# Expert stage of a transformer layer: row loads on two queues, deeper buffers, three PSUM banks per layer

## The diff under test

Odd tiles' rows beyond the first six are loaded by ScalarE's DMA queue, the others by SyncE's. The row at which a tile begins is now one whole word per tile (`block_row`), where two tiles shared a packed word. The row slots go from six to eight (`LR`), the expert slots from six to eight (`EX`), the transposed rows from three to four (`TR`), the hidden slots from three to five (`HR`). In PSUM both halves of layer 1's output share one bank and rotate over three, and layer 2's output rotates over three. Layer 2, the bias and the send of a tile come one tile step later in each engine's order (s-5, s-6, s-6 in place of s-4, s-5, s-5). In the attention stage the second of a step's scatters is issued after `part_l`, and in the steps t = 16 to 19 it moves from unit 3 to unit 4, behind the variance work of that unit. The residual matmul of the third chunk from the end is issued after the last bias. The diff, with the smaller declarations left out:

```diff
     assert E * PIECES <= P
-    HR = 3
+    LR = 8
+    EX = 8
+    TR = 4
+    HR = 5
     YR = 10
     EXPERT_BITS = 4
-    BLOCK_BITS = 10
     assert E <= 1 << EXPERT_BITS and EXPERT_BITS * XR <= 24
     assert 17 * (E - 1) < 1 << 8 and REGION // P == 33
-    assert REGION % P == 0 and E * (REGION // P) < 1 << BLOCK_BITS and XR % 2 == 0
+    assert REGION % P == 0 and E * REGION < 1 << 24 and XR % 2 == 0
     def on(s):
...
         esum = sb("esum", [P, NT])
         wgt = sb("wgt", [P, NT, 2])
-        assert PIECE <= XR + YR
-        tile_rows = sb("tile_rows", [P, XR + YR, ROW])
-        rows = tile_rows[:, 0:XR]
-        y_rows = tile_rows[:, XR:XR + YR]
+        assert PIECE <= LR + YR and EX * SIZE <= NP * 3 * T
+        tile_rows = sb("tile_rows", [P, LR + YR, ROW])
+        rows = tile_rows[:, 0:LR]
+        y_rows = tile_rows[:, LR:LR + YR]
         pad = tile_rows[:, 0:PIECE]
-        rows_t = sb("rows_t", [P, HR, P])
-        expert_now = probs[:, :, :].rearrange("p n q -> p (n q)")[:, 0:XR * SIZE].rearrange("p (s n) -> p s n", s=XR)
+        rows_t = sb("rows_t", [P, TR, P])
+        expert_now = probs[:, :, :].rearrange("p n q -> p (n q)")[:, 0:EX * SIZE].rearrange("p (s n) -> p s n", s=EX)
         hT = sb("hT", [P, HR, FC, P])
         got = [stack[:, :, :, :].rearrange("p r h q -> p (r h q)").bitcast(F32)[:, 0:NT * D].rearrange(
...
         top_i = M[0][:, T + TT * E:T + TT * E + TT * 8].bitcast(U32).rearrange("p (i k) -> p i k", i=TT)
-        hidden = [S[i // FC][:, (i % FC) * 512:(i % FC) * 512 + P] for i in range(2 * FC)]
+        hidden = (S[0][:, 0:FC * P], S[0][:, 512:512 + FC * P], S[1][:, 0:FC * P])
+        result = (S[1][:, 512:512 + D], M[0][:, 0:D], M[1][:, 0:D])
         wqk_in = sem("wqk_in")
...
         def scatters(t, u):
-            return {3: (0,), 4: (1,), 5: (2,), 6: (3,)}.get(u, ()) if t >= B + 4 else {2: (0,), 3: (1,), 4: (2,), 5: (3,)}.get(u, ())
+            if t >= B + 4:
+                return {3: (0,), 4: (1,), 5: (2,), 6: (3,)}.get(u, ())
+            if t >= B:
+                return {2: (0,), 4: (1,), 5: (2,), 6: (3,)}.get(u, ())
+            return {2: (0,), 3: (1,), 4: (2,), 5: (3,)}.get(u, ())
         def experts_of(eng, turn):
             return eng.value_load(expert_word[0:1, bass.ds(turn, 1)], min_val=0, max_val=(1 << EXPERT_BITS * XR) - 1)
...
             run(sp, body)
-            sp.wait_ge(words_done, 2)
-            def blocks_of(i):
-                return sp.value_load(block_word[0:1, bass.ds(i, 1)], min_val=0, max_val=(1 << 2 * BLOCK_BITS) - 1)
-            first_blocks = [blocks_of(i) for i in range(XR // 2)]
-            blocks = [0]
+            sp.wait_ge(words_done, 1)
+            def first_row(s):
+                return sp.value_load(block_row[0:1, bass.ds(s, 1)]).with_bounds(min_val=0, max_val=E * REGION)
+            first_rows = [first_row(s) for s in range(XR)]
             def load_rows(s, q, turn):
-                if is_tile(s):
-                    if q % 2 == 0:
-                        blocks[0] = first_blocks[s // 2] if s < XR else blocks_of(turn * (XR // 2) + q // 2)
-                    n = (blocks[0] >> BLOCK_BITS * (q % 2)) & ((1 << BLOCK_BITS) - 1)
-                    n = n.with_bounds(min_val=0, max_val=E * (REGION // P))
+                if is_tile(s) and (s % 2 == 0 or s < XR):
+                    n = first_rows[s] if s < XR else first_row(s)
                     if s == 0:
                         for i in range(R):
                             sp.wait_ge(scattered[i], 16 * 2 * TT * len(range(i, B, R)))
                         sp.wait_ge(padded, 16)
                         sp.wait_ge(pieces_sent, 16)
-                    wait_apart(sp, rows_turned, s - XR + 1, ids_copied)
-                    sp.dma_start(rows[:, q], sorted_rows[bass.ds(n * P, P)]).then_inc(rows_in[q], 16)
+                    wait_apart(sp, ids_copied, s - LR + 1)
+                    sp.dma_start(rows[:, s % LR], sorted_rows[bass.ds(n, P)]).then_inc(rows_in[s % LR], 16)
             run_tiles(sp, load_rows)
...
                         pool.tensor_scalar(var_eps[:, :], moments[:, :, 1], EPS, None, ALU.add).then_inc(var_done, 1)
                         pool.wait_ge(var_done, t - 4)
                         pool.tensor_tensor(rstd[:, :], var_eps[:, :], minus_half[:, 0:TT], ALU.pow).then_inc(rstd_done, 1)
+                    if u == (0 if early(t) else 3) and on(t):
+                        if t >= R:
+                            pool.wait_ge(stacked[r], stack_count(t - R))
+                        pool.wait_ge(m_split, t + 1)
+                        pool.tensor_tensor(part_l[:, r], rest[:, :, :], part_m[:, r], ALU.subtract).then_inc(l_split, 1)
                     for n in scatters(t, u) if on(t - 6) else ():
                         q = (r - 6) % R
                             pool.wait_ge(iotas, 6)
                             pool.indirect_dma_start(sorted_rows, bass.IndirectOffsetOnAxis(ap=pad_at[0:E * PIECES, 0:1], axis=0),
                                                     pad[0:E * PIECES].rearrange("p j d -> p (j d)"), None).then_inc(pieces_sent, 16)
-                    if u == (0 if early(t) else 3) and on(t):
-                        if t >= R:
-                            pool.wait_ge(stacked[r], stack_count(t - R))
-                        pool.wait_ge(m_split, t + 1)
-                        pool.tensor_tensor(part_l[:, r], rest[:, :, :], part_m[:, r], ALU.subtract).then_inc(l_split, 1)
                     if u == 3 and t == 0:
                         zero_keys(range(2, R))
                     if u == 3 and t == 1:
...
             run(pool, body)
             def send(s, q, turn):
-                if is_tile(s - 5):
-                    slot = (s - 5) % YR
-                    pool.wait_ge(y_biased, s - 4)
+                if is_tile(s - 6):
+                    slot = (s - 6) % YR
+                    pool.wait_ge(y_biased, s - 5)
                     pool.indirect_dma_start(results, bass.IndirectOffsetOnAxis(ap=y_rows[:, slot, D:ROW].bitcast(U32), axis=0),
                                             y_rows[:, slot, 0:D], None, bounds_check=2 * N - 1, oob_is_err=False).then_inc(sent[slot], 16)
...
             act.wait_ge(wt, 1)
             act.activation(exp2[:, :], diff[:, :], ACT.Exp).then_inc(exp2_done, 1)
-            act.activation(warm[:, :], minus_half[:, 0:1], ACT.Gelu).then_inc(warmed, 1)
+            act.activation(warm[:, :], minus_half[:, 0:1], ACT.Gelu)
+            act.wait_ge(words_done, 1)
             def layers(s, q, turn):
                 if is_tile(s):
                     act.wait_ge(rows_turned, s + 1)
-                    after(act, h_ready, FC * (s - HR + 1))
-                    act.copy(rows_t[:, s % HR], (G, O)[s % 2][:, 0:P]).then_inc(rows_copied, 1)
+                    after(act, h_ready, FC * (s - TR + 1))
+                    act.copy(rows_t[:, s % TR], (G, O)[s % 2][:, 0:P]).then_inc(rows_copied, 1)
                 if is_tile(s - 2):
                     after(act, layer2_done, s - 2 - HR + 1)
+                    act.wait_ge(h_ready, FC * (s - 1))
                     for f in range(FC):
-                        act.wait_ge(h_ready, FC * (s - 2) + f + 1)
-                        act.activation(hT[:, (s - 2) % HR, f], hidden[s % 2 * FC + f], ACT.Gelu,
-                                       bias=expert_now[:, (s - 2) % XR, AT_B1 + f:AT_B1 + f + 1]).then_inc(gelu_done, 1)
+                        act.activation(hT[:, (s - 2) % HR, f], hidden[(s - 2) % 3][:, f * P:f * P + P], ACT.Gelu,
+                                       bias=expert_now[:, (s - 2) % EX, AT_B1 + f:AT_B1 + f + 1]).then_inc(gelu_done, 1)
+                if (s + XR) % 2 and is_tile(s + XR):
+                    ahead = s + XR
+                    n = act.value_load(block_row[0:1, bass.ds(ahead, 1)]).with_bounds(min_val=0, max_val=E * REGION)
+                    wait_apart(act, ids_copied, ahead - LR + 1)
+                    act.dma_start(rows[:, ahead % LR], sorted_rows[bass.ds(n, P)]).then_inc(rows_in[ahead % LR], 16)
                 n = s - XR
                 if n == 0:
                     act.wait_ge(wt, 4)
...
             dve.tensor_tensor(expert_part[:, :].rearrange("p (i q) -> p i q", q=XR),
                               G[0:1, 0:LISTED].rearrange("p (i q) -> p i q", q=XR),
                               expert_unit[:, None, :].broadcast_to([1, LISTED // XR, XR]), ALU.mult).then_inc(tile_parts, 1)
-            dve.scalar_tensor_tensor(out=block_part[:, :].rearrange("p (i q) -> p i q", q=2),
-                                     in0=G[0:1, P:P + LISTED].rearrange("p (i q) -> p i q", q=2), scalar=float(E * (REGION // P)),
-                                     in1=block_unit[:, None, :].broadcast_to([1, LISTED // 2, 2]),
-                                     op0=ALU.min, op1=ALU.mult).then_inc(tile_parts, 1)
-            dve.wait_ge(tile_parts, 2)
```

(62 more changed lines are left out.)

## What the kernel has to compute

```python
x = layernorm(x + attention_block(x))        # attention_block ends with its own layer norm
probs = softmax(x @ gate_w.T)                # 14 experts
top2_p, top2_i = top_k(probs, 2)
w = top2_p / max(top2_p.sum(-1), 1e-10)
hh = gelu(einsum('nd,edf->nef', x, w1) + b1)         # exact
all_out = einsum('nef,efd->ned', hh, w2) + b2
moe = w[:, 0:1] * all_out[n, top2_i[:, 0]] + w[:, 1:2] * all_out[n, top2_i[:, 1]]
x = layernorm(x + clip(x + moe, -100, 100))
```

## The kernel as it stood

| | before |
|---|---|
| median of 3 runs | 459.53 us |
| the profiled execution, its time | 456.33 us |
| span of the profile | 454.6 us |
| TensorE (PE) busy | 355.2 us, 78% |
| VectorE (DVE) busy | 309.5 us, 68% |
| ScalarE (ACT) busy | 280.8 us, 62% |
| GpSimd (POOL) busy | 301.8 us, 66% |
| result sends, 77 (POOL) | 79.2 us busy, mean 1029 ns, 33.4 us idle before them |
| row scatters, 64 (POOL) | 65.6 us busy, mean 1025 ns |
| expert copies, 77 (DVE) | 46.6 us busy, mean 606 ns |
| row loads, 77 (SP queue) | 1.9 us from issue to landing, 64.5 KB each |

### One profiled run, no edit

How to read it: one execution, slowest core, us unless ns; L and a number is a source line. 1 busy time by engine, 2 the same in 40 slices (tenths; PEclk the granted TensorE clock), 3 DMA queues, 4 the chain that set the end, 5 groups by cost and what they waited for, 6 DMA issues and landing times. The chain is left out here.

```text
span 454.6 us, 12846 instructions
## 1 busy us (share of the span) xinstructions
PE 355.2 (78%) x4156; PEld 256.6 (56%) x4156; DVE 309.5 (68%) x963; ACT 280.8 (62%) x685; POOL 301.8 (66%) x480
## 2 busy tenths in 40 slices
PE   6457898989898998899888874317998898887860
PEld 4234555556556565565555543207997788774860
DVE  6745667897788779777967745354775676650496
ACT  2115667677867776776757673216997898770064
POOL 7411446777877787788777688752777777775281
PEclk9558999999999999999989999557999999998895
DMA  4422233443343434443321130033333333320853
GB/s 131 122 65 68 78 98 87 117 109 107 106 128 104 108 98 122 114 114 100 103 85 46 40 69 18 23 118 81 102 102 97 91 105 95 100 63 10 257 174 116
DMA packets 72974, 44.02 MB, mean 97 GB/s; under 512 B 13233, under 2 KB 68931, under 8 KB 72796
## 3 DMA queue, kind: packets, MB, share of 16 engines
q1 hardware_dynamic: 66650, 33.11, 27.5%
q0 software_dynamic: 4640, 9.36, 6.2%
q10 hardware_dynamic: 1618, 0.73, 0.7%
HBM read 18.54 MB, written 12.36 MB: 68 GB/s over the span
## 5 line engine op out<-in xcount | busy, mean ns | idle before, releaser
L1014 DVE TENSOR_REDUCE row_max<-M 128x4 f32<-128x1024 f32 (+1 forms) x96 | 117.1, 1219 | 30.6 <-PE M L1339 29.4
L775 ACT ACTIVATE probs<-S 128x768 f32<-128x768 f32 x128 | 102.5, 816 | 42.7 <-PE S L1308 28.4
L730 POOL DMA_INDIRECT results<-tile_rows x77 | 79.2, 1029 | 33.4 <-issue 20.1
L695 POOL DMA_INDIRECT sorted_rows<-x,row_no x64 | 65.6, 1025 | 34.1 <-DVE row_no L1046 22.6
L1333 PE MATMUL M<-k_stack,q_stack 64*128 64x128 bf16 (+1 forms) x512 | 39.8, 257 | 31.6 <-DVE row_max L1014 29.6
L1199 DVE COPY probs<-experts 128x642 f32 x77 | 46.6, 606 | 23.8 <-DVE tile_rows L1208 21.6
L1534 PE MATMUL M<-probs,hT 128*128 128x128 f32 x308 | 51.3, 291 | 10.5 <-DVE tile_rows L1208 9.3
L668 POOL TENSOR_SCALAR_AFFINE_SELECT probs<-probs 128x256 f32<-128x256 f32 x128 | 49.3, 410 | 14.8 <-ACT probs L775 14.3
L1358 PE MATMUL O<-probs,diag 128*32 128x256 f32 (+1 forms) x1024 | 55.3, 335 | 1.4 <-DVE row_chosen L1059 1.4
L1534 PEld LDWEIGHTS M<-probs,hT 128*128 128x128 f32 x308 | 40.8, 193 | 17.0 <-issue 10.3
L871 ACT ACTIVATE hT<-S,probs 128x128 f32<-128x128 f32 x154 | 48.6, 364 | 2.8 <-PE S L1527 1.6
(11 more groups left out here) (218 smaller groups left out, 716.3 us busy)
## 6 DMA issues: line engine op xcount, KB each, us to landing
q_stack<-diag SPq DMA_DIRECT2D x96, 64.0 KB
k_stack<-diag SPq DMA_DIRECT2D x85, 64.0 KB
tile_rows<-sorted_rows SPq DMA_DIRECT2D x77, 64.5 KB, 1.9
experts<-in_L_ffn_w_dram SPq DMA_DIRECT2D x28, 128.0 KB
xin<-in_L_attn_target_dram SPq DMA_DIRECT2D x16, 128.0 KB, 3.3
xres<-in_L_attn_target_dram SPq DMA_DIRECT2D x16, 128.0 KB, 3.2
out_dram<-probs SPq DMA_DIRECT2D x8, 256.0 KB, 2.3
q_stack<-results SPq DMA_DIRECT2D x7, 256.0 KB, 3.2
```

The costliest lines, as they stand in the source:

```text
L695: pool.indirect_dma_start(sorted_rows, bass.IndirectOffsetOnAxis(ap=row_no[:, q * 2 * TT + n:q * 2 * TT + n + 1], axis=0), x2[:, q, n % 2, ...
L730: pool.indirect_dma_start(results, bass.IndirectOffsetOnAxis(ap=y_rows[:, slot, D:ROW].bitcast(U32), axis=0), y_rows[:, slot, 0:D], None, ...
L775: act.activation(probs[:, n].rearrange("p (a q) -> p a q", a=2), S[n % 2][:, :].rearrange("p (a q) -> p a q", a=2)[:, :, 0:T + P], ACT.Exp ...
L1014: dve.tensor_reduce(row_max[:, (r - 2) % R, :, g0:g0 + ng, half], M_both[:, :].rearrange("p (a h k) -> p a h k", a=2, h=ng), X, ALU.max).t ...
```

## Forecast, written ahead of the run

The prediction took the expert stage to be bound by GpSimd's sends. Its terms, -1.0 (stretched sends) + 1.0 (later first send) - 1.0 (drain), summed to -1 us, giving 458.5 us, between 453.5 and 466 us.

## On the chip

The edit hardly moved the run time (+0.36%).

| | before | after |
|---|---|---|
| median, 41 runs each | 458.08 us (455.94 to 460.16) | 459.84 us (456.35 to 462.5) |
| ratio | | 1.0036, 95% interval 1.0021 to 1.0050 |
| profiled execution, its time | 456.33 us | 461.25 us |
| span | 454.6 us | 459.5 us |

A forecast was written before the change was run, and what follows sets the result against it.

The forecast's parts named there:

- the drain: Attention stage's four draining steps: second scatter moves behind the variance work, bringing the tail forward up to 1.3 us, say 1.
- the swap with the low part only reorders GpSimd: Attention stage, while batches still enter: second scatter issued after `part_l` only changes GpSimd's order; no time given in the sum.
- The pace of the sends in the expert stage: Expert stage: bound by GpSimd's sends, 0.98 us and 0.30 us of issue each; 76 steps would take 97.3 us.
- The give-back of 1 us: Expert stage: of 4.1 us excess, in sends stretched beside expert copies, about 1 us is regained.
- The later first send: Expert stage start: the longer pipeline puts the first send one tile later, +1.0 us.
- ScalarE as a new limit: Expert stage: odd tiles' loads at 0.8 us on ScalarE add some 9 us: 468 us; slower by over 1%: 0.18.

## Looking back

### Why the prediction was wrong

**The outcome.** The kernel became 0.36% slower (1.0021 to 1.0050; 459.84 against 458.08 us), and the cause is the order of GpSimd's work in the attention stage: the second scatter of each step now stands between the low part `part_l` and the small variance work of the second norm. With only this order changed in the kernel before, the time rose by 0.85% (0.55 to 1.16%), 460.92 against 457.95 us, and each step took 15.8 us in place of 15.4 us. With only this order put back in the changed kernel, it was 456.39 us, 0.31% below the kernel before (0.09 to 0.53%), and the steps took 15.4 us. I had forecast 458.5 us, 1 us below the 459.53 us known then; the time lay within the range of 453.5 to 466 us, on the other side of no change. With the old order put back the rest of the change was worth -1.6 us (456.39 against 457.95 us). That this is near my -1 us is luck: I had put the gain into the drain, whose old order was back in that kernel, and expected the rest to cancel.

**The step that failed: "the swap with the low part only reorders GpSimd".** The second scatter had been running for nothing: it filled the 1.3 us in which GpSimd would otherwise wait for ScalarE's middle part, which ends 2.3 us after the first scatter starts. Behind the low part it costs its full 1.0 us plus issue, and what comes next in GpSimd's order was a link of the loop that sets the step: variance work, then ScalarE's normalised rows (now waiting 0.95 us), then TensorE's transposes of them (now waiting 0.40 us) ahead of the score matmuls in its order. The variance work came 1.15 us later and ScalarE's rows 1.05 us. Before, these rows had been ready 0.65 us ahead of TensorE's turn for them (165.55 and 166.20 us), so only about 0.4 us of the delay was left, which is TensorE's new wait and what each step grew by: +3.8 us over ten steps in the traces. My sum had put the swap at nothing without a reason; it was worth +3.0 us of median time (460.92 against 457.95 us). I had the order of GpSimd's operations and their times in the timeline, and did not ask what the scatter had been hiding behind.

**What in GpSimd's delay counted.** In a kernel in which the second scatter came behind the variance work as well, the idle 1.3 us stayed and the last masks of the probabilities were as late as in the changed kernel (11.7 us after the first scatter), yet the step was 15.4 us and the time 456.72 us. The third and fourth scatter came later there too. Of all that was delayed, only the variance work lengthened the step.

**The pace of the sends in the expert stage: right.** I had put the stage down to GpSimd's 77 sends of 0.98 us and 0.30 us of issue. They took 101.4 us before and 101.2 us after, for all the new queues and buffers; VectorE's wait for sends to land rose from 9.4 to 25.5 us within 325 to 410 us, while its wait for its own bias fell from 18.8 to 4.7 us. Here the faster feed of a stage whose last engine is full turned into waiting at that engine's buffers. The give-back of 1 us that I put on stretched sends is 0.3 us in this pair of traces, and between 0.2 and 1.8 us with the three other kernels that have the new expert stage.

**The later first send: the right way, its size not settled.** I had +1.0 us. From the start of the last scatter to that of the first send it was 315.12 - 303.91 = 11.2 us before and 321.11 - 309.61 = 11.5 us after; it was 12.4 us with the old order in the changed kernel, and 11.7 us in the kernel before with the new order. So the delay is 0.3 us in one pair and 1.2 us in the other.

**The drain: the gain was not seen.** I gave 1 us to the second scatter leaving its place ahead of the variance work in the last steps. With that slot kept and the rest of the order put back the kernel took 456.65 us, with all of it put back 456.39 us. The mechanism is the one that made the steady steps longer, read the other way, but here it was not seen to pay. From the first scatter of step 16 to the last of all, the four traces with the new slot show 66.4 to 68.2 us and the two with the old slot 67.5 and 67.7 us, which does not decide it.

**ScalarE as a new limit: did not happen.** It now issues 35 of the 77 row loads, and with the old order put back the kernel with these loads is 0.3% faster than before, not 9 us slower. I had asked what happens if a load costs ScalarE 0.8 us; in the changed kernel the shortest stretch from a pair of Gelus to the next diagonal with a load between was 0.89 us, against 0.51 us without one, so a load itself cost it about 0.4 us. What within the expert-stage part earns that 0.3% stays open: the sends took 100.0 us in that trace, 101.2 us in the changed kernel's, 99.7 us (415.62 - 315.97) in that of the kernel with the scatter behind the variance work, but 101.2 us again in the equally fast kernel with only the steady order put back. From the last send's start to the end it was 37.0 to 38.5 us in all six traces. Single traces do not separate this from chance.

### What to carry to other kernels

Before moving an operation "behind" another on an in-order engine, look up what the earlier slot was: if the operation filled a wait, moving it puts its whole duration in front of everything behind, and the question is then which of those is a link of the loop that sets the step. Moved once more, behind that link, the same operation cost nothing again here. And if two independent parts are changed together, measure each alone: here +0.85% and -0.31% had hidden in +0.36%.

### What was not expected of the hardware

Result sends and expert copies seem to lengthen each other, and only where one starts at certain moments of the other. Timeline of the profile before, two sends and two copies:

```profile
320.41 0.98 POOL L730 DMA_INDIRECT results<-tile_rows  x1 [0.30 <-issue]
...
320.97 0.74 DVE L1199 COPY probs<-experts 128x642 f32 x1 [0.29 <-DVE tile_rows L1208]
...
321.69 1.10 POOL L730 DMA_INDIRECT results<-tile_rows  x1 [0.30 <-issue]
...
322.18 0.50 DVE L1199 COPY probs<-experts 128x642 f32 x1 [0.21 <-DVE tile_rows L1208]
```

The first copy started 0.56 us into a send and took 0.74 us. The second started 0.49 us into the next send and took its usual 0.50 us, and it was the send that grew, from 0.98 to 1.10 us. This repeats through the trace: copies that started 0.12 to 0.49 us into a send all took 0.49 or 0.50 us, those that started 0.56 to 0.57 us into one took 0.73 to 0.75 us, but for one of 0.64 us. A send took 1.23 to 1.26 us where a copy had started 0.10 to 0.12 us ahead of it, and all 19 sends of more than 1.05 us overlap a copy. But so do 47 of the 58 others, so it is the moment of the start that counts, not the overlap.

The Trainium skill ("SBUF — State Buffer", section "SBUF: two separate sides") calls the port pair that GpSimd shares with VectorE, when VectorE is in a two-port mode, an exclusive lock: who starts first has it for the whole instruction, and the other "fully blocks". The trace agrees that they disturb each other, but not on the size: it is 0.12 to 0.32 us, and a copy that started 0.12 to 0.49 us into a send did not wait for the send's end. No run here took the copies away to show the cause.
